# Gated cross-attention with routed experts: the context's transposed copy from 32x32 blocks on VectorE, and W2 in 512-byte pieces

### What is the reference?

```python
# x 32x224x512, ctx 32x750x512, all float32; one head of width 512
x = x + tanh(g_xattn) * xattn(layernorm(x), ctx)
x = x + tanh(g_ffn) * ffn(layernorm(x))

def xattn(x, ctx):
    q, k, v = x @ Wq.T + bq, ctx @ Wk.T + bk, ctx @ Wv.T + bv
    return (x + softmax(q @ k.T / sqrt(512)) @ v) @ Wo.T + bo

def ffn(x):                       # 32 groups' worth of experts x 4 sets, 32 tokens to a group
    logits = einsum('bntd,des->bntes', grouped, Wc) + bc + tie
    perm = (logits == max over t)
    inner = relu(einsum('bnesd,esdf->bnesf', permuted, W1) + b1)
    result = einsum('bnesf,esdf->bnesd', inner, W2) + b2     # W2: 32 x 4 x 512 x 32
    return einsum('bnesd,bntes->bntd', result, perm)
```

### What was edited?

The context of each batch is loaded a second time, in pieces of 512 bytes, into a buffer of 32x32 blocks; VectorE transposes each of four slices in place, ScalarE writes the high part from that buffer and VectorE the remainder. The 24 TensorE transposes and the eight PSUM fills go. The features of the transposed form stand in another order, so the weight product is written in that order. The context as it lies has one buffer in place of two and is loaded in rows of 2 KB. In the down stage W2 is loaded in pieces of 512 bytes, split by expert instead of by output half, and the matmul's output view undoes the order.

```diff
-    ctx_v = ctx_d.rearrange("b (p c) d -> b p c d", c=KC)
+    KJ, KB = sh.KJ, sh.KB            # 30, 25
+    ctx_v = ctx_d.rearrange("b (c p) d -> b p c d", c=KC)
+    ctxB_v = ctx_d.rearrange("b (n j) (a c) -> b a j n c", j=KJ, a=4)
...
-        ctx_raw = [sb(f"ctx_raw{p}", [KP, KC, C]) for p in range(2)]
+        ctx_raw = sb("ctx_raw", [KP, KC, C])
+        ctxB = sb("ctx_blocks", [P, KB, DT, 32])
...
+        def load_ctx_blocks(sp, b):
+            for blk in range(4):
+                sp.dma_start(ctxB[32 * blk:32 * blk + KJ, :, :, :].rearrange("p n m i -> p n (m i)"), ctxB_v[b, blk]).then_inc(ctxB_in, 16)
...
 # SyncE
-                    if now and after:
-                        sp.wait_ge(ctxT_ready, ev(s, 8, 7))
+                    if now and nxt:
                         sp.wait_ge(ctx_low, ev(s, KC, KC - 1))
-                        load_ctx(sp, s + 2, par)
+                        load_ctx(sp, s + 1)
...
                         load_xn(sp, s + 2)
+                        sp.wait_ge(ctxT_low, ev(s + 1, DT, DT - 1))
+                        load_ctx_blocks(sp, s + 2)
...
 # ScalarE
+                    def ctxT_highs(ms):
+                        for m in ms:
+                            act.wait_ge(ctx_turned, ev(f, DT, m))
+                            act.activation(ctxTH[:, m, :].rearrange("p (n j) -> p n j", j=KJ), ctxB[:, :, m, 0:KJ],
+                                           ACT.Copy).then_inc(ctxT_high, 1)
...
-                        ctxT_highs(range(4))
+                        ctxT_highs(range(DT))
                     if now:
                         ...
                         oT_highs(0)
-                    if nxt:
-                        ctxT_highs(range(4, 8))
-                    if now:
                         oT_highs(1)
...
 # VectorE
+                    def turn_ctx(ms):
+                        dve.wait_ge(ctxB_in, 64 * ev(f, 1))
+                        for m in ms:
+                            dve.transpose(ctxB[:, :, m, :], ctxB[:, :, m, :]).then_inc(ctx_turned, 1)
+                    def ctxT_lows(ms):
+                        for m in ms:
+                            dve.wait_ge(ctxT_high, ev(f, DT, m))
+                            dve.tensor_tensor(ctxTL[:, m, :].rearrange("p (n j) -> p n j", j=KJ), ctxB[:, :, m, 0:KJ],
+                                              ctxTH[:, m, :].bitcast(F32).rearrange("p (n j) -> p n j", j=KJ),
+                                              ALU.subtract).then_inc(ctxT_low, 1)
...
+                        turn_ctx(range(1))
                     if now:
                         for n in range(3):
                             low_pair(pTL, pTH, "pT", s, 3, n, pT_high, pT_low, KP)
                     if nxt:
-                        ctxT_lows(range(1))
+                        turn_ctx(range(1, DT))
                         add_direct(0)
...
-                    if nxt:
-                        ctxT_lows(range(1, 4))
...
                         oT_lows(0)
                     if nxt:
-                        ctxT_lows(range(4, 8))
+                        ctxT_lows(range(DT))
                     if after:
                         x_stats(dve, g)
...
 # TensorE: ctx_turn, its 24 transposes and their waits go
-                        ctx_turn(f, s, par, range(1))
...
-                        ctx_turn(f, s, par, range(1, 4))
...
-                        ctx_turn(f, s, par, range(4, 8))
...
 # down stage
-    w2_v = a["L0_ffn_W2"].rearrange("g s (q t y e) f -> s q t y g (e f)", q=4, t=2, e=2)
+    w2_v = a["L0_ffn_W2"].rearrange("g s (q y t e) f -> s q y g (t e f)", q=4, t=2, e=2)
...
+                    for c in range(CB):
+                        dve.wait_ge(w2_in[2 * q + c], 64)
+                        gs = slice(c * KG, (c + 1) * KG)
+                        to = w2T[:, gs, q * QW:(q + 1) * QW].rearrange("p g (t y e) -> p g t y e", t=2, e=2)
                         for e in range(2):
+                            ins = dve.transpose(to[:, :, :, :, e], w2_raw[:, q, gs, :, e, :])
...
-                                    mm = pe.matmul(ps[64 * c:64 * c + 64, (n + i) % RING, x * QW:(x + 1) * QW],
+                                    out = ps[64 * c:64 * c + 64, (n + i) % RING, x * QW:(x + 1) * QW]
+                                    mm = pe.matmul(out.rearrange("p (y t e) -> p t y e", t=2, e=2),
                                                    wide[par][at, g, :, :].rearrange("p e n -> p (e n)"),
-                                                   w2T[at, g, q * QW:(q + 1) * QW], start=True, stop=True)
+                                                   w2T[at, g, q * QW:(q + 1) * QW].rearrange("p (t y e) -> p t y e", t=2, e=2),
+                                                   start=True, stop=True)
```

More of the change, by code:

```diff
@@ L40, in __init__ @@
         self.NB = self.Q // self.G
+        self.KJ = 30
+        self.KB = self.K // self.KJ
         self.T = self.B * self.Q
@@ L84, in attention_and_routing @@
         mv1, mv2 = (sb(f"mean_var{n}", [P, 2, 2]) for n in (1, 2))
-        ctx_raw = [sb(f"ctx_raw{p}", [KP, KC, C]) for p in range(2)]
+        ctx_raw = sb("ctx_raw", [KP, KC, C])
+        ctxB = sb("ctx_blocks", [P, KB, DT, 32])
         x = [sb(f"x{p}", [P, 2, C]) for p in range(2)]
         xn = sb("xn", [P, 2, C])
-        ctx_in = [sem(f"ctx_in{p}") for p in range(2)]
+        ctx_in = sem("ctx_in")
         x_in = [sem(f"x_in{p}") for p in range(2)]
         xn_in = sem("xn_in")
+        ctxB_cleared, ctxB_in = sem("ctx_blocks_cleared"), sem("ctx_blocks_in")
         st1 = sb("bn_stats1", [P, 2, 6])
@@ L104, in load_xn, with load_ctx @@
                 sp.dma_start(xn[0:n, q, :], x_d[b, q0:q0 + n, :]).then_inc(xn_in, 16)
-        def load_ctx(sp, b, par):
-            sp.dma_start(ctx_raw[par][:, :, :], ctx_v[b]).then_inc(ctx_in[par], 16)
+        def load_ctx(sp, b):
+            sp.dma_start(ctx_raw[:, :, :], ctx_v[b]).then_inc(ctx_in, 16)
+        def load_ctx_blocks(sp, b):
+            for blk in range(4):
+                sp.dma_start(ctxB[32 * blk:32 * blk + KJ, :, :, :].rearrange("p n m i -> p n (m i)"), ctxB_v[b, blk]).then_inc(ctxB_in, 16)
         def x_stats(dve, b):
@@ L160, in weights, with by_block, in_place @@
                 summed = wsem("bias_summed")
+                def by_block(row):
+                    return row.rearrange("p (m a i) -> p a m i", m=DT, a=4)
+                def in_place(row):
+                    return row.rearrange("p (a m i) -> p a m i", a=4, m=DT)
                 with nc.Block() as block:
@@ L179, in _ @@
                         load_xn(sp, 0)
-                        load_ctx(sp, 0, 0)
+                        sp.wait_ge(ctxB_cleared, 1)
+                        load_ctx_blocks(sp, 0)
+                        load_ctx(sp, 0)
                         load_x(sp, 0, 0)
-                        load_ctx(sp, 1, 1)
                         load_x(sp, 1, 1)
@@ L186, in _ @@
                     def _(pool):
+                        pool.memset(ctxB[:, :, :, :], 0.0).then_inc(ctxB_cleared, 1)
                         pool.memset(ident[:, :], 0.0).then_inc(iota, 1)
@@ L231, in _ @@
                             for h in range(DT):
-                                mm = pe.matmul(ps[:, 6, t:t + 1], raw["Wk"][:, h, t * P:(t + 1) * P], cols[:, 0, h:h + 1],
-                                               start=(h == 0), stop=(h == DT - 1))
+                                for blk in range(4):
+                                    at = slice(blk * P + 32 * t, blk * P + 32 * t + 32)
+                                    mm = pe.matmul(ps[32 * blk:32 * blk + 32, 6, t:t + 1], raw["Wk"][:, h, at], cols[:, 0, h:h + 1],
+                                                   start=(h == 0), stop=(h == DT - 1))
                         mm.then_inc(rows, 1)
@@ L250, in _, with product_highs @@
                     def _(act):
-                        def product_highs(dst, first, bank):
+                        def product_highs(dst, first, bank, view):
                             for t in range(DT):
                                 act.wait_ge(product, first + t + 1)
-                                act.activation(dst[:, t, :], ps[:, bank + t, :], ACT.Copy).then_inc(high, 1)
+                                act.activation(view(dst[:, t, :]), ps[:, bank + t, :].rearrange("p (a m i) -> p a m i", a=4, m=DT),
+                                               ACT.Copy).then_inc(high, 1)
                         for h in range(DT):
@@ L264, in _ @@
                         act.activation(gate[:, :], g_raw[:, :], ACT.Tanh).then_inc(gate_done, 1)
-                        product_highs(qkH, 0, 4)
+                        product_highs(qkH, 0, 4, by_block)
                         for t in range(DT):
@@ L268, in _, with product_lows @@
                             act.activation(woH[:, t, :], ps[:, t, :], ACT.Copy).then_inc(high, 1)
-                        product_highs(wvoH, DT, 0)
```

(49 more changed lines are left out.)

### Where does the old version spend its time?

The page is one execution under the profiler, slowest core; times in us unless marked ns, Lnnn a source line. Parts: engine busy times, 40 slices in busy tenths (PEclk is TensorE's granted clock), DMA queues, the critical chain, the costliest instruction groups (busy, mean ns, idle before and its releaser), DMA issues. The chain is left out here.

```text
span 1855.0 us, 46434 instructions
## 1 busy us (share of the span) xinstructions
PE 1726.7 (93%) x18368; PEld 1526.9 (82%) x18368; DVE 1157.9 (62%) x2096; ACT 725.1 (39%) x1459; POOL 484.2 (26%) x546
## 2 busy tenths in 40 slices
PE   8999999999999999999999999999748997399898
PEld 6898999998999998999998999998636776366665
DVE  4566667666666666666666666666423443487576
ACT  3343344343344343344343344343213443255454
POOL 0224223224223224322224322223033330021120
PEclk9999999999999999999999999999868999599999
DMA  6122232222232222232222232221195223965554
GB/s 197 55 74 79 87 104 95 73 73 78 86 104 95 73 73 78 85 103 96 73 73 78 86 103 96 73 73 36 34 288 150 69 69 77 176 163 149 144 158 141
DMA packets 190768, 186.44 MB, mean 101 GB/s; under 512 B 76320, under 2 KB 154656, under 8 KB 186528
## 3 DMA queue, kind: packets, MB, share of 16 engines
q1 hardware_dynamic: 190656, 184.74, 33.5%
HBM read 135.16 MB, written 49.55 MB: 100 GB/s over the span
## 5 line engine op out<-in xcount | busy, mean ns | idle before, releaser
L480 POOL TENSOR_TENSOR ctxL<-ctx_raw,ctxH 125x512 fp32r<-125x512 f32 x192 | 253.5, 1355 | 36.6 <-ACT ctxH L568 36.6
L728 PE MATMUL ps<-probsTL,ctxH 125*128 125x224 f32 x768 | 216.3, 282 | 0.0
L496 ACT ACTIVATE probs<-ps,exp_shift 128x750 f32<-128x750 f32 x64 | 56.7, 886 | 403.8 <-DVE exp_shift L601 403.8
L730 PE MATMUL ps<-probsTH,ctxH 125*128 125x224 f32 x768 | 210.7, 274 | 0.0
L729 PE MATMUL ps<-probsTH,ctxL 125*128 125x224 f32 x768 | 210.1, 274 | 0.0
L473 POOL TENSOR_TENSOR x<-x,out_bias_row 128x512 f32<-128x512 f32 x64 | 81.1, 1289 | 450.9 <-DMA x<-in_x 442.9
L1400 PE MATMUL ps_down<-w2T,hidden_wide 64*64 64x128 f32 x3584 | 125.4, 289 | 59.4 <-DVE w2T L1333 37.1
L1400 PEld LDWEIGHTS ps_down<-w2T,hidden_wide 64*64 64x64 f32 x3584 | 108.8, 143 | 83.5 <-issue 80.8
L728 PE MATMUL ps<-ctxTL,atH 128*96 128x376 f32 (+1 forms) x512 | 172.6, 337 | 0.9 <-DVE x L638 0.9
L729 PE MATMUL ps<-ctxTH,atL 128*96 128x376 f32 (+1 forms) x512 | 171.1, 334 | 0.0
L730 PE MATMUL ps<-ctxTH,atH 128*96 128x376 f32 (+1 forms) x512 | 170.8, 334 | 0.0
(11 more groups left out here) (141 smaller groups left out, 4090.2 us busy)
## 6 DMA issues: line engine op xcount, KB each, us to landing
ctx_raw<-in_ctx SPq DMA_DIRECT2D x32, 1500.0 KB
x_pairs<-x_scratch SPq DMA_DIRECT2D x56, 256.0 KB, 3.7
out<-x_pairs SPq DMA_DIRECT2D x56, 256.0 KB, 2.4
tok<-halves_scratch SPq DMA_DIRECT2D x3, 3584.0 KB, 29.1
xn<-in_x SPq DMA_DIRECT2D x32, 256.0 KB, 3.1
x<-in_x SPq DMA_DIRECT2D x32, 256.0 KB, 4.3
x_scratch<-x SPq DMA_DIRECT2D x32, 256.0 KB, 2.0
halves_scratch<-token_halves SPq DMA_DIRECT2D x32, 256.0 KB, 2.9
```

The costliest lines, as they stand in the source:

```text
L480: pool.tensor_tensor(ctxL[:, c, :], ctx_raw[1 - par][:, c, :], ctxH[:, c, :].bitcast(F32), ALU.subtract).then_inc(ctx_low, 1)
L496: act.activation(probs[0:n, q, :].rearrange("p (a b) -> p a b", b=KH), score_view(q), ACT.Exp, bias=shift[0:n, q, 1:2], scale=SCALE, accum ...
L728: pe.matmul(out, lh, rl, start=first, stop=False)
L730: return pe.matmul(out, lh, rh, start=False, stop=last)
```

### How long did it take before?

| | |
|---|---|
| median of 3 runs | 1854.55 us (1852.96 to 1857.98) |
| the profiled execution's own time | 1856.86 us |
| its span in the trace | 1855.0 us, granted clock 0.964 |
| TensorE matmuls busy (PE) | 1726.7 us, 93% |
| VectorE (DVE) | 1157.9 us, 62% |
| ScalarE (ACT) | 725.1 us, 39% |
| GpSimd (POOL) | 484.2 us, 26% |
| stretch 600 to 1035 us (attention): PE, DVE, ACT, POOL busy | 435.0, 295.3, 171.7, 134.6 us |
| stretch 1550 to 1855 us (down stage): PE, DVE, ACT, POOL busy | 240.0, 193.5, 136.1, 33.6 us |

### What did the forecast say?

The prediction took TensorE's issue, never idle in the attention stage, as the bound: 1854.5 - 82 (transposes) + 16 (wait) - 9 (W2) + 3 (start) = about 1782 us, range 1758 to 1815 us.

### What happened to the run time?

The edit saved 3.7% of the run time.

The changed kernel takes 1786.49 us (median of 4 runs, 1784.92 to 1788.41) against 1853.87 us for the kernel before; the ratio is 0.9628, with a 95% interval of 0.9613 to 0.9644. By that interval it is 66 to 72 us less.

A forecast was written before the change was run, and what follows sets the result against it.

The forecast's parts named there:

- The 24 transposes cost 0.107 us each, 2.6 us a batch, 82 us in all.: Attention stage: taking 24 transposes a batch off TensorE, at 0.107 us each, saves 2.6 us a batch, 82 us in all.
- VectorE has the time for the turning.: Attention stage: VectorE, busy about 27 us of 39.5, can take some 7.6 us of new work a batch against 4.3 us.
- All remainders and the statistics stand ahead of the second half of oTL: 0.5 us of new wait a batch, 16 us.: Attention stage: TensorE arrives 2.6 us earlier, VectorE barely earlier, so 0.5 us of new wait a batch, 16 us.
- W2 in longer pieces: 9 us.: Down stage, the last: pieces twice as long should bring W2 sooner, saving 9 us.
- The start gets 3 us longer.: Start: a larger load before the first turn makes it about 3 us longer.
- The way to slower, VectorE held up by GpSimd.: Attention stage: GpSimd stretches eight new VectorE operations from 7.6 to 23 us, kernel about 2,020 us; chance of slower 0.05.

### Why was the prediction right?

The main cause: TensorE was never idle in the steady part of the attention stage (435.0 us busy of 435 between 600 and 1035 us), and the change took 24 transposes a batch off it. With those transposes put back unread and everything else of the change kept, the kernel took 1855.9 us, as before (ratio 0.9999), and its step 39.75 us, as before (39.76 us). The changed kernel took 1786.5 us against a forecast of 1782 us.

- **"The 24 transposes cost 0.107 us each, 2.6 us a batch, 82 us in all."** Right. Between the kernel with the transposes back (39.75 us a step) and the one where VectorE makes the second half of oTL, the remainder of the attention's output, ahead of the statistics, so that TensorE doesn't wait for it (37.22 us), the step differs by 2.53 us. That is 0.106 us a transpose and 79.3 us over the 31 steps between the first and the last store. The price had to be taken from the distance between starts: the profile's mean of one such transpose is 0.27 us, and 24 of those would have been 6.5 us a batch.
- **"VectorE has the time for the turning."** Right. A turn took 0.98 us (0.93 forecast), a remainder 0.93 us (1.0 forecast). In the stretch from 600 to 1035 us VectorE was busy 348.7 of 435 us, 80%, and it was 68% before.
- **"All remainders and the statistics stand ahead of the second half of oTL: 0.5 us of new wait a batch, 16 us."** Right in place and cause, too large in size. TensorE's first matmul on oTL started 0.24 us late and the next another 0.1 us. With that half made ahead of the statistics the wait went and the kernel took 1774.6 us; the step fell from 37.51 to 37.22 us. So the term is 0.29 us a batch, 9.5 us in all.
- **"W2 in longer pieces: 9 us."** The right direction, more than twice too large. With that part alone the kernel became 1.9 to 5.4 us faster. The error was to expect that halving the number of pieces would speed up the load by much. A megabyte of W2 came every 4.91 to 5.31 us in pieces of 512 bytes and every 5.46 to 5.59 us in pieces of 256, and the first wait of TensorE hardly moved (22.42 to 21.97 us): it waits for a quarter of W2 and for its transposes either way. The page "DMA: Bandwidth & Descriptors" of the Trainium skill, section Specifications, puts the least transfer for full rate at 512 bytes; by that one would look for a step between these two sizes. The traces show one of 7% in the mean.
- **"The start gets 3 us longer."** Right in size for a wrong reason, and hidden in the sum: the first store of a batch came at 104.40 us against 104.00 us. VectorE's first turn did not wait for the load. But in the first batch nothing runs beside the turns and remainders, TensorE stood 6.3 us before its first scores (0.9 us before the change), and the way from VectorE's first work on the transposed copy to the first store took 3.1 us more. The weight products ahead of it ended 2.7 us sooner, at a granted clock of 1.00 against 0.91, and made up for it; why the clock was higher is open.
- **The way to slower, VectorE held up by GpSimd.** It did not happen. All 96 turns and all 96 remainders between 300 and 1200 us took 0.96 to 1.00 us and 0.93 to 0.94 us, and in the step shown the last two of three turns (650.04 to 652.82 us together) ran in part or wholly while GpSimd added the bias (651.57 to 654.11 us), at 0.97 us each. The effect itself is there for another operation: the normalisation of 512 columns, one and the same line of the kernel, took 0.54 us in the first batch, where GpSimd stood still, and 1.51 us in the later ones, where it subtracted. The page "SBUF — State Buffer" of the Trainium skill, section Who interferes with whom, says that a VectorE operation with at most one SBUF input, outside the two-port modes, doesn't contend with GpSimd, and that one with two SBUF inputs does, against a GpSimd operation that reads. The turns agree with the first. The remainders have two inputs in SBUF, but they never met GpSimd, which in the step shown was idle from 654.11 to 661.88 us around them (656.68 to 660.17 us), so no run here shows what they would take beside it.

The measured terms are 79.3 us saved, 9.5 given back, 3.5 for W2 and 0.4 lost at the start, 73 us in all, where the forecast had 72 and the ratio gives 69. The large term was right. That the small ones came out so close in sum is luck: the wait was forecast 6.5 us too high and the start 2.6 us, W2 5.5 us and the transposes 2.7 us too good, and these errors cancel.

The 4 us between 73 and 69 I did not settle. They are inside what the runs vary by: in the profiled executions the up stage, whose code is the same everywhere, took from 222.1 to 231.2 us, and single executions of the kernel before ranged from 1851.0 to 1860.1 us.

### What carries over to other kernels?

Where one engine is never idle, an operation taken off it is worth the distance between its starts, not its mean duration, and an engine that is idle a third of the time can take the work at a higher price per element. Then look at the order on the receiving engine: work moved there stands ahead of something that the busy engine will now want sooner, and one swap in that order was worth another 0.5% here (9.5 us in the attention stage). Put the removed operations back unread, with all the rest of the change kept, to learn whether the gain is theirs; it takes one run. And look at the first batch by itself: work that is covered in every later step stands open there.

### What did the runs show of the hardware?

- VectorE turned a 128x800 float32 buffer in place, in 32x32 blocks, in 0.98 us, 1.2 ns a column, at about the rate of the turns out of place (2.37 us for two of 1,024 columns). TensorE's 125x125 float32 transposes cost 0.106 us each in the stream, while each is listed with 0.27 us.
- Loading 1.5 MB more a step, in pieces of 512 bytes, was not on the path: the DMA rate from 600 to 1035 us rose from 85 to 130 GB/s, and with TensorE's transposes back the step had its old length to 0.01 us.
- The up stage, which no version here changes, varied by 9 us from trace to trace. The windows of that stage, in the kernel with W2's change alone and in the one with the transposes back (us, busy times with counts, then the granted clock, DMA share and GB/s):

```profile
1344.47:1566.57 222.10, 178.07 (x4664) 149.75 (x4664) 85.91 (x168) 77.19 (x144) 57.50 (x63) 0.91 0.50 132
```

```profile
1344.04:1575.26 231.22, 182.19 (x4664) 153.62 (x4664) 86.00 (x168) 77.21 (x144) 57.31 (x62) 0.88 0.48 127
```

Both stages run the same instructions, 4,664 matmuls; one had a mean clock of 0.91 and took 222.1 us, the other 0.88 and 231.2 us. The clock is only part of it: in two other traces the stage took 224.9 and 227.0 us at 0.88. A difference of a few microseconds between two single traces can be this alone.
